# Two small attentions: the inversion of the softmax sums and the output product of each group moved two batches later

## What was changed

For group g (batches 4g to 4g+3) the outputs of the last batch are copied in step 4g+4. Before, ScalarE inverted the sums in step 4g+6 and the product and the residual followed in step 4g+7; now they stand in steps 4g+8 and 4g+9. With 33 steps (0 to 32), the product of the group before the last no longer falls into the loop and is done after it, ahead of the last group's.

```diff
     def finished(b):
-        return b // 4 - 1 if b % 4 == 3 and b >= 7 else None
+        return b // 4 - 2 if b % 4 == 1 and b >= 9 else None
...
                 if finished(b) is not None:
                     multiply_out(finished(b))
+            multiply_out(NG - 2)
             multiply_out(NG - 1)
...
-            normalise(NG - 1)
-            add_output(NG - 1)
+            for g in (NG - 2, NG - 1):
+                normalise(g)
+                add_output(g)
...
-                if b % 4 == 2 and b >= 6:
-                    invert(b // 4 - 1)
+                if b % 4 == 0 and b >= 8:
+                    invert(b // 4 - 2)
...
                 if finished(b) is not None:
                     copy_output(finished(b))
+            copy_output(NG - 2)
             invert(NG - 1)
             copy_output(NG - 1)
```

## What the kernel has to compute

```python
# L1: 16 heads of depth 8, mask over the keys
qh, kh, vh = _split_heads(q @ wq + bq), _split_heads(k @ wk + bk), _split_heads(v @ wv + bv)
logits = jnp.einsum('bhqd,bhkd->bhqk', qh, kh) * scale
logits = logits + mask.astype(logits.dtype) * -1000000000.0
attn = jax.nn.softmax(logits, axis=-1)
out = jnp.einsum('bhqk,bhkd->bhqd', attn, vh)
out = out.transpose(0, 2, 1, 3).reshape(q.shape[0], -1, D_MODEL)
return out @ wo + bo
# L2: the same with a fixed mask over (query, key)
...
x = x + jnp.tanh(g_xattn[1]) * _L1_xattn_ref(_layernorm(x, axis=-1), ctx_1024, ctx_1024, mask, ...)
x = x + jnp.tanh(g_xattn[2]) * _L2_xattn_ref(_layernorm(x, axis=-1), ctx_1024, ...)
```

## The kernel as it stood

| what | value |
|---|---|
| time, median of 3 | 3806.25 us (3804.93 to 3808.74) |
| the profiled execution's own time | 3804.99 us |
| its span in the trace | 3803.3 us |
| TensorE matmul busy | 3420.9 us (90%) |
| VectorE busy | 2512.9 us (66%) |
| ScalarE busy | 2483.6 us (65%) |
| GpSimd busy | 514.4 us (14%) |
| mean granted TensorE clock | 0.947 |
| steps of the first small attention | 1004.5 to about 1231 us |
| steps of the second small attention | about 1330 to 1610 us |

### One profiled run, no edit

The page is one execution under the profiler, slowest core; times in us unless marked ns, Lnnn a source line. Parts: engine busy times, 40 slices in busy tenths (PEclk is TensorE's granted clock), DMA queues, the critical chain, the costliest instruction groups (busy, mean ns, idle before and its releaser), DMA issues. The chain is left out here.

```text
span 3803.3 us, 77715 instructions
## 1 busy us (share of the span) xinstructions
PE 3420.9 (90%) x26495; PEld 2687.8 (71%) x26590; DVE 2512.9 (66%) x4490; ACT 2483.6 (65%) x6381; POOL 514.4 (14%) x767
## 2 busy tenths in 40 slices
PE   7999988999876679779999989999899998889998
PEld 5888866777554345458888868888688886557776
DVE  4777758888454545367777757777566665567776
ACT  4777766888444424455555557777577776759997
POOL 2222210000111100100101012222122221001000
PEclk8999999999898689889999989999899999979999
DMA  3000000000222042100000000000000000000000
GB/s 87 1 0 0 0 1 17 12 11 1 72 67 54 16 112 57 47 17 9 17 8 9 0 7 0 0 0 0 1 1 0 0 0 0 1 12 12 17 6 22
DMA packets 92367, 65.92 MB, mean 17 GB/s; under 512 B 39896, under 2 KB 77472, under 8 KB 92192
## 3 DMA queue, kind: packets, MB, share of 16 engines
q1 hardware_dynamic: 92192, 63.59, 6.3%
HBM read 44.68 MB, written 18.89 MB: 17 GB/s over the span
## 5 line engine op out<-in xcount | busy, mean ns | idle before, releaser
L1651 DVE TENSOR_TENSOR f_h_lo<-f_h,f_h_hi 128x512 fp32r<-128x512 f32 x832 | 594.2, 717 | 173.3 <-ACT f_h_hi L1606 163.0
L1604 ACT ACTIVATE f_h<-score,b 128x512 f32<-128x512 f32 x544 | 377.8, 694 | 75.1 <-PE score L1507 50.3
L1606 ACT ACTIVATE f_h_hi<-score,b 128x512 fp32r<-128x512 f32 x544 | 375.9, 691 | 0.0
L1505 PE MATMUL score<-f_x_hi,f_w_hi 128*128 (+1 forms) x832 | 351.4, 422 | 15.3 <-DVE f_x_lo L1624 15.3
L1505 PE MATMUL bank<-f_h_hi,f_w_hi 128*128 128x512 f32 x832 | 326.6, 393 | 1.4 <-DVE f_h_lo L1651 1.0
L1507 PE MATMUL score<-f_x_lo,f_w_hi 128*128 (+1 forms) x832 | 327.1, 393 | 0.0
L1506 PE MATMUL score<-f_x_hi,f_w_lo 128*128 (+1 forms) x832 | 325.6, 391 | 0.0
L1507 PE MATMUL bank<-f_h_lo,f_w_hi 128*128 128x512 f32 x832 | 324.4, 390 | 0.0
L1506 PE MATMUL bank<-f_h_hi,f_w_lo 128*128 128x512 f32 x832 | 323.5, 389 | 0.0
L1596 ACT ACTIVATE f_silu<-score 128x512 f32<-128x512 f32 x256 | 153.2, 599 | 220.5 <-PE score L1507 220.3
L749 ACT ACTIVATE work_layer<-work_layer 128x128 f32<-128x128 f32 x512 | 199.1, 397 | 123.1 <-DVE work_layer L695 123.1
(11 more groups left out here) (337 smaller groups left out, 8461.6 us busy)
## 6 DMA issues: line engine op xcount, KB each, us to landing
qk_rows<-work_layers SPq DMA_DIRECT2D x16, 512.0 KB, 4.6
work_layers<-qk_rows SPq DMA_DIRECT2D x128, 64.0 KB
o_rows<-work_layers SPq DMA_DIRECT2D x128, 64.0 KB
work_layers<-o_rows SPq DMA_DIRECT2D x32, 256.0 KB, 3.0
raw_experts<-in_L_ffn_W SPq DMA_DIRECT2D x16, 256.0 KB, 3.0
raw_experts<-in_L_ffn_We SPq DMA_DIRECT2D x16, 256.0 KB, 2.9
work_layer<-in_x SPq DMA_DIRECT2D x8, 256.0 KB, 3.5
work_layer<-in_ctx SPq DMA_DIRECT2D x8, 256.0 KB, 3.7
```

What stands on the lines that cost most here:

```text
L1505: pe.matmul(bank, wh[:, at:at + P], hi, start=first, stop=False)
L1604: act.activation(slot(h, j % NH), HBANK[j], fn, bias=f.b1[:, at:at + 1]).then_inc(h_ready, 1)
L1606: act.activation(slot(hh, j), HBANK[j], fn, bias=f.b1[:, at:at + 1]).then_inc(hi_ready, 1)
L1651: dve.tensor_tensor(slot(hl, j), slot(h, j % NH), slot(hh, j).bitcast(F32), ALU.subtract).then_inc(lo_ready, 1)
```

## Measured

Faster: a run takes 1.1% less time than it did.

The changed kernel takes 3763.98 us (median; 3761.55 to 3765.56), the kernel before 3806.78 us beside it: ratio 0.9887, with a 95% interval of 0.987 to 0.9904, so 1.1% faster or 43 us. The profiled execution has a span of 3763.6 us, against 3803.3 us before.

The account below looks back on a forecast made before the run. The prediction took TensorE to set the pace in both small attentions, except where ScalarE holds it up. Waits removed, inversions' cost and clock, 32.7 - 4 + 7, gave about 36 us less: 3770 us, range 3757 to 3788 us.

Parts of the forecast that it names:

- The cause: Both small attentions: ScalarE's logarithm of the sums waits for their load, two exponentials behind it, so TensorE stops; 32.7 us removable.
- Idle time removed: TensorE's waits for exponentials in both small attentions vanish: 25.9 + 6.8 = 32.7 us, before 4 us taken off.
- the 4 us: Taken off for all groups: logarithm and exponential stay between the pairs of exponentials, and most of them fits ScalarE's slack.
- The clock: First attention: if the stop causes the clock dip, about 1 us comes back in each of 7 groups, 7 us.
- The end: Product of the group before the last moves behind the loop, fits ScalarE's 9.5 us last-load wait, costs about nothing.
- The way to the other side: Step 4g+9: value projection and output product in bank X stop TensorE 3 us in 12 steps; 3814 us; slower 0.02.

## Review

### Why the prediction was right

The prediction was 36 us less, 3770 us, with a range of 3757 to 3788 us; measured were 43 us less, 3764 us. The main cause of the gain is that ScalarE no longer waits for the load of the softmax sums with exponentials behind it that TensorE needs: in the first small attention TensorE's idle time fell by 22.9 us, and its matmuls, which had run at the lower clock behind each stop, by another 12.3 us.

**The cause.** The prediction said that ScalarE's logarithm stood too close behind the load, with two exponentials behind it and TensorE behind those. With the product alone moved and the inversion left in place the kernel took 3802.05 us (before: 3808.41 us beside it); with the inversion one step later in that same kernel it took 3762.08 us. With only the load issued earlier, and every computing engine's list as before, it took 3792.42 us. With ScalarE held up for 4 us by extra logarithms at the new place, with no load to wait for, 34 of the 37 us of the first attention came back. The "Rules for kernel authors" of the Trainium skill's page "DMA: Bandwidth & Descriptors" say the same of transfers in general: issue them early and wait for them late. The traces agree: ScalarE waited 24.1 us for the sums in the loop of the first attention before, and not at all after.

**Idle time removed.** The prediction counted 25.9 us of TensorE's waits for the exponentials in the first attention and 6.8 us in the second, and took 4 us off for the inversions that still stand between the exponentials: 28.7 us. Measured were 22.9 and 5.2 us of idle time, 28.1 us. It was right to count TensorE's waits and not ScalarE's: ScalarE's waits in the second attention were 11.3 us, and the attention became 6.0 us shorter. That the 4 us came out near the mark is partly luck. In the first attention 3.0 of the 25.9 us did not come back; the waits that are left account for them otherwise: 0.2 us for exponentials, a wait of 1.1 us for a copy of results at the end of the loop, and 1.7 us more of waits for VectorE's maxima (5.1 instead of 3.4 us).

**The clock, the step that was mis-sized.** The prediction gave it 7 us, 1 us for each of seven stops, read from one stretch of 8 us at 0.86 behind the first stop. Measured were 12.3 us. Two things were missed. The stretch of the first stop itself, at a mean of 0.92, held part of the fall too (8 x 0.08, 0.6 us). And the first stop has one of the short falls, 3.4 us long: behind the second and the fifth the clock stayed low for about 7 us, behind the last one for about 10, and behind the sixth stop, of 2.1 us, it did not fall at all. The trace before, in stretches of 2 and of 4 us around the second and the last of these falls (length, busy us of PE, PEld, DVE, ACT and POOL, granted clock, DMA share, GB/s):

```profile
1082.00:1084.00 2.00, 0.92 (x16) 0.95 (x20) 0.00 (x0) 1.91 (x4) 1.39 (x2) 0.66 0.00 0
1084.00:1086.00 2.00, 2.00 (x28) 1.59 (x23) 0.84 (x2) 0.80 (x2) 1.78 (x2) 0.50 0.03 8
1086.00:1088.00 2.00, 2.00 (x34) 1.36 (x36) 1.64 (x3) 0.29 (x1) 0.00 (x0) 0.50 0.00 0
1088.00:1090.00 2.00, 2.00 (x41) 1.51 (x38) 0.76 (x2) 0.72 (x2) 0.00 (x0) 0.63 0.00 0
...
1204.00:1208.00 4.00, 3.58 (x37) 2.89 (x38) 0.69 (x1) 2.33 (x5) 3.02 (x3) 0.50 0.00 0
1208.00:1212.00 4.00, 4.00 (x32) 2.18 (x30) 0.00 (x0) 1.62 (x3) 0.00 (x0) 0.50 0.00 0
```

TensorE is busy in nearly all of these stretches, so each microsecond at 0.50 delays work. One stretch behind one stop was too small a sample. Read in stretches of 1 us over the whole loop, the clock that is missing behind the stops adds up to 17 us, 15 of them while TensorE was busy, and this would have given an estimate nearer to the 12.3 us that came back.

**The end.** The prediction said that the product of the group before the last would fit into ScalarE's wait for the last load and cost nothing. It did: from the last result copy to the table load it is 19.56 us in both traces. The sum lacked one small term: the output product that left the loop for that wait no longer takes TensorE's time there, 2.0 us in the first attention, where it ran at the lower clock, and 1.1 us in the second. So 22.9 us of idle time, 12.3 us of clock and 2.0 us of product in the first attention and 6.0 us in the second make 43.2 us, against 42.8 us between the medians.

**The way to the other side.** The prediction feared that the value projection and the output product, now in one step and in the same PSUM bank, would stop TensorE for 3 us each time. It did not: in neither attention does the trace after show a wait of TensorE for ScalarE's output copy, and the kernel with only this crowding and none of the relief (the product alone moved) was not slower but 0.15% faster (interval 0.04 to 0.26%).

### What to carry to other kernels

On an engine that works through its list in order, look for an instruction that waits for a transfer while work that others need stands behind it, and move it back by one stage of the pipeline: here one step was worth 40 us and a second one nothing more. Count the waits of the engine that sets the pace, not those of the engine that waits for the transfer, and add what the stops cost in clock, read over the whole stage and not behind one stop. Where the consumer can't move, look at what stands ahead of the load in the DMA queue's list: putting the load ahead of four or five other transfers brought 0.5% by itself (0.33 to 0.66%).

### What the runs showed of the hardware

The clock behind short stops was costlier than I had expected. Before, the granted clock fell to 0.50, the 1.2 GHz level, behind six of the seven stops in the loop of the first attention (the six lasted 3.7 to 4.3 us, the other one 2.1 us), and stayed there for 3.4 to about 10 us, mostly while TensorE was busy again; with no stops it was 1.00 in every stretch of 1 us from 1040 us to the end of the loop. With stops of about 4 us, made by extra work on ScalarE, it fell behind all six; with stops of 2.1 us, made in the same way, behind three of six. In the second attention before, where TensorE was busy in 90% of the loop, waits for exponentials of at most 1.5 us left it at 1.00. The Trainium skill's page "TensorE: Matmul & The Clock Gate" ("What's actually happening") says that the clock has two levels, half and full; in stretches of 1 us the traces agree, with 0.50 or 1.00 and values between only where it switches. Why it fell behind some of the equal stops of 2.1 us and not behind others was not settled here.
